# A fused attention and expert layer: the inputs of its head packed into other transfers, and the first products in another order

## What was changed

The identity and x of the first group make up the first transfer alone (320 KB). The second (465.5 KB) holds the query, key, value and router weights with their biases and w1 of four blocks; the third (440.5 KB) the small inputs and the rest of w1; w2 (512 KB) has a transfer of its own. Their issuers and the waits ahead of the issues stay. On TensorE the set-up products wait for the second transfer, with 11 keep_warm products ahead of them in place of 9; the row products and the first lead products go by halves of the group. ScalarE makes w1_hi ahead of the copies of x, and takes over the copy of the second half of xT from VectorE. VectorE waits for the second transfer ahead of bqk, and for the third ahead of the logits.

```diff
-WARM = 9
+WARM = 11
...
 A_ID = GT
-A_Q = A_ID + P
+A_W = A_ID + P
+A_Q = 0
 A_BQ = A_Q + D
 A_BK = A_BQ + 1
 A_K = A_BK + 1
 A_ROW = A_K + D
-A_W = A_ROW + VW
-
-
-
-L_ROW = QUAD * P
+A_W1 = A_ROW + VW
+
+
+
+L_ROW = 0
...
-        set_up, set_up_late = ps_hid[QUAD - 1], ps_hid[QUAD - 2]
+        set_up, set_up_late = ps_hid[QUAD - 1], ps_b
...
             sp.dma_start(first_in[:], first_d).then_inc(first_landed, 16)
 
             sp.wait_ge(first_landed, 16)
-            sp.dma_start(weights[:], weights_d).then_inc(weights_in, 16)
+            sp.dma_start(third[:], third_d).then_inc(third_landed, 16)
+            sp.dma_start(w2[:], w2_d).then_inc(w2_in, 16)
             sp.dma_start(later[:], later_d).then_inc(later_in, 16)
             sp.dma_start(x_byT[:], xT_d).then_inc(xT_in, 16)
...
             act.activation(g_hi[:], set_up[:, 0:D], ACT.Copy).then_inc(g_hi_ready, 1)
-
+            act.wait_ge(second_landed, 16)
+            w1_early, w1_rest = slice(0, W1_ENDS[0] * P), slice(W1_ENDS[0] * P, E * H)
+            act.activation(w1_hi[:, w1_early], w1_cols(w1_early), ACT.Copy).then_inc(w1_hi_ready, 1)
             act.wait_ge(xT_mm, 1)
             act.activation(xT[0][:, 0:HT, :], xk_first[0], ACT.Copy).then_inc(xT_ready, 1)
             act.activation(xT_hi[:, first(0)], xk_first[0], ACT.Copy).then_inc(xT_hi_ready, 1)
-            act.wait_ge(second_landed, 16)
-            w1_early, w1_rest = slice(0, W1_ENDS[0] * P), slice(W1_ENDS[0] * P, E * H)
-            act.activation(w1_hi[:, w1_early], w1_cols(w1_early), ACT.Copy).then_inc(w1_hi_ready, 1)
-            act.wait_ge(xT_late_ready, 1)
-            act.activation(xT_hi[:, first(1)], xk_first[1], ACT.Copy).then_inc(xT_hi_ready, 1)
             act.wait_ge(setup_mm, 2)
             act.activation(lean_b[:], set_up_late[:, 0:1], ACT.Copy).then_inc(rowb_ready, 1)
-            act.activation(b1_hi[:], second[:, L_B1:L_UNIT], ACT.Copy).then_inc(b1_ready, 1)
-            act.activation(unit_hi[:], second[:, L_UNIT:L_W], ACT.Copy).then_inc(b1_ready, 1)
-            act.activation(b2_parts[:], second[:, L_B2:L_B1], ACT.Copy).then_inc(b2_hi_ready, 1)
-            act.wait_ge(weights_in, 16)
+            act.wait_ge(xT_mm, 2)
+            act.activation(xT[0][:, HT:, :], xk_first[1], ACT.Copy).then_inc(xT_late_ready, 1)
+            act.activation(xT_hi[:, first(1)], xk_first[1], ACT.Copy).then_inc(xT_hi_ready, 1)
+            act.wait_ge(third_landed, 16)
+            act.activation(b1_hi[:], third[:, L_B1:L_UNIT], ACT.Copy).then_inc(b1_ready, 1)
+            act.activation(unit_hi[:], third[:, L_UNIT:L_W], ACT.Copy).then_inc(b1_ready, 1)
+            act.activation(b2_parts[:], third[:, L_B2:L_B1], ACT.Copy).then_inc(b2_hi_ready, 1)
             act.activation(w1_hi[:, w1_rest], w1_cols(w1_rest), ACT.Copy).then_inc(w1_hi_ready, 1)
             act.wait_ge(u_ready, 1)
             evacuate_keys(0)
             evacuate_route(0)
+            act.wait_ge(w2_in, 16)
             w2_early, w2_late = slice(0, W2_ENDS[0] * D), slice(W2_ENDS[0] * D, NB * D)
-            act.activation(w2_hi[:, w2_early], w2_cols(w2_early), ACT.Copy).then_inc(w2_hi_ready, 1)
+            act.activation(w2_hi[:, w2_early], w2[:, w2_early], ACT.Copy).then_inc(w2_hi_ready, 1)
...
             norm_stats_first(1)
             norm_apply(0, range(0, HT))
-            dve.tensor_tensor(bqk[:], first_in[:, A_BQ:A_BK], first_in[:, A_BK:A_K], ALU.mult).then_inc(bqk_ready, 1)
+            dve.wait_ge(second_landed, 16)
+            dve.tensor_tensor(bqk[:], second[:, A_BQ:A_BK], second[:, A_BK:A_K], ALU.mult).then_inc(bqk_ready, 1)
             norm_apply(0, range(HT, NT))
-            dve.tensor_copy(ident_bf[:], first_in[:, A_ID:A_Q]).then_inc(ident_ready, 1)
+            dve.tensor_copy(ident_bf[:], first_in[:, A_ID:A_W]).then_inc(ident_ready, 1)
             dve.wait_ge(g_hi_ready, 1)
             dve.tensor_tensor(g_lo[:], set_up[:, 0:D], g_hi[:].bitcast(F32), ALU.subtract).then_inc(g_lo_ready, 1)
-            dve.wait_ge(xT_mm, 2)
-            dve.tensor_copy(xT[0][:, HT:, :], xk_first[1]).then_inc(xT_late_ready, 1)
             split_x_first(0)
-            dve.wait_ge(second_landed, 16)
+            dve.wait_ge(third_landed, 16)
             top_logits(0, 0)
             split_x_first(1)
             top_logits(0, 1)
...
+            lead = [(ps_hid[b], slice(b * P, (b + 1) * P)) for b in range(QUAD)]
+
+            def lead_high(h):
+
+
+                wait(pe, xT_hi_ready, h + 1)
+                if h == 0:
+                    wait(pe, g_lo_ready, 1)
+                for acc, w in lead:
+                    pe.matmul(acc[:, first(h)], w1_hi[:, w], xT_hi[:, first(h)], start=h == 0, stop=False)
+
             def lead_hidden():
 
-                lead = [(ps_hid[b][:], slice(b * P, (b + 1) * P)) for b in range(QUAD)]
-
-                wait(pe, rowb_ready, 1)
-                wait(pe, g_lo_ready, 1)
-                for acc, w in lead:
-                    pe.matmul(acc, w1_hi[:, w], cols(xT_hi, 0), start=True, stop=False)
                 key_products(0)
                 for acc, w in lead:
-                    pe.matmul(acc, w1_hi[:, w], cols(xT_lo, 0), start=False, stop=False)
+                    pe.matmul(acc[:], w1_hi[:, w], cols(xT_lo, 0), start=False, stop=False)
                 pe.wait_ge(ident_ready, 1)
                 spread_route(0)
                 wait(pe, w1_lo_ready, 1)
                 for acc, w in lead:
-                    pe.matmul(acc, w1_lo[:, w], cols(xT_hi, 0), start=False, stop=False)
+                    pe.matmul(acc[:], w1_lo[:, w], cols(xT_hi, 0), start=False, stop=False)
...
+            def row_tile(n, t):
+                bank = (ps_a, ps_b)[t // 2]
+                return pe.matmul(bank[:, (t % 2) * SEQ:(t % 2) * SEQ + VW], xT[n % 2][:, t, :], row_w,
+                                 start=True, stop=True)
+
+            def first_rows(h):
+
+                if h == 0:
+                    wait(pe, xT_ready, 1)
+                else:
+
+                    wait(pe, xT_late_ready, 1)
+                for t in range(h * HT, (h + 1) * HT):
+                    part = row_tile(0, t)
+                part.then_inc(rows_mm, 1)
+
             def row_products(n):
 
 
@@ -776,11 +796,7 @@
                     wait(pe, sc_ready, 1)
                 wait(pe, xT_ready, n + 1)
                 for t in range(NT):
-                    if n == 0 and t == HT:
-                        wait(pe, xT_late_ready, 1)
-                    bank = (ps_a, ps_b)[t // 2]
-                    part = pe.matmul(bank[:, (t % 2) * SEQ:(t % 2) * SEQ + VW], xT[n % 2][:, t, :], row_w,
-                                     start=True, stop=True)
+                    part = row_tile(n, t)
...
             keep_warm(WARM)
-            pe.wait_ge(first_landed, 16)
-            wq, wk = first_in[:, A_Q:A_BQ], first_in[:, A_K:A_ROW]
-            pe.matmul(set_up[:, S_G:S_U], wk, first_in[:, A_Q:A_BK], start=True, stop=True)
-            pe.matmul(set_up[:, S_U:S_C], wq, first_in[:, A_BK:A_ROW], start=True, stop=True).then_inc(setup_mm, 1)
+            pe.wait_ge(second_landed, 16)
+            wq, wk = second[:, A_Q:A_BQ], second[:, A_K:A_ROW]
+            pe.matmul(set_up[:, S_G:S_U], wk, second[:, A_Q:A_BK], start=True, stop=True)
+            pe.matmul(set_up[:, S_U:S_C], wq, second[:, A_BK:A_ROW], start=True, stop=True).then_inc(setup_mm, 1)
             transpose_first(0)
             pe.wait_ge(bqk_ready, 1)
             pe.matmul(set_up_late[:, 0:1], ones[:], bqk[:], start=True, stop=True).then_inc(setup_mm, 1)
             keep_warm(1)
             transpose_first(1)
-            pe.wait_ge(roww_ready, 1)
-            row_products(0)
+            first_rows(0)
+            lead_high(0)
+            first_rows(1)
+            lead_high(1)
             lead_hidden()
             quad_gates(0, 0)
...
-        "in_first": np.concatenate([x_rows[:, 0:GT], np.eye(P, dtype=np.float32), wq, b[0:D, None],
-                                    b[D:2 * D, None], wk, rows_w], axis=1),
-        "in_second": np.concatenate([w1[:, 0:QUAD * P], np.broadcast_to(rows_b, (P, VW)), ranks, expert_gates(),
-                                     b2, np.concatenate([b1] * Q), b1.reshape(NB, P).T], axis=1),
-        "in_weights": np.concatenate([w1[:, QUAD * P:], w2], axis=1),
+        "in_first": np.concatenate([x_rows[:, 0:GT], np.eye(P, dtype=np.float32)], axis=1),
+        "in_second": np.concatenate([wq, b[0:D, None], b[D:2 * D, None], wk, rows_w, w1[:, 0:QUAD * P]], axis=1),
+        "in_third": np.concatenate([np.broadcast_to(rows_b, (P, VW)), ranks, expert_gates(), b2,
+                                    np.concatenate([b1] * Q), b1.reshape(NB, P).T, w1[:, QUAD * P:]], axis=1),
+        "in_w2": w2,
         "in_later": np.concatenate([decay_mask(), x_rows[:, GT:]], axis=1),
```

(29 more changed lines are left out.)

## What the kernel has to compute

```python
xn = _layernorm(x)
# attention
q, k, v = jnp.split(xn @ W_qkv.T + b_qkv, 3, axis=-1)
M = jnp.where(idx[:, None] >= idx[None, :], ALPHA ** diff, 0.0)
scores = jnp.einsum('bqd,bkd->bqk', q, k) / dim_sqrt * M
attention = scores @ v
# experts: the one with the highest logit
routed_idx = jnp.argmax(x_flat @ router_w.T + router_b, axis=-1)
h = jax.nn.relu(x_flat @ w1 + b1)          # for each expert, 32 wide
y = jax.nn.relu(h @ w2 + b2)
out = x + attention + y_all[routed_idx, jnp.arange(n)]
```

## Where the time went without the edit

| what | value |
|---|---|
| time, median of 3 runs | 84.36 us (84.33 to 84.36) |
| time of the profiled execution | 84.31 us |
| span of the profiled execution | 82.5 us |
| TensorE busy | 77.5 us, 94% of the span |
| VectorE, ScalarE, GpSimd busy | 58.8, 35.6, 21.2 us |
| first_in, 529.5 KB, issue to landing | 3.2 us |
| second, 440.5 KB, issue to landing | 4.1 us |
| weights, 768 KB, issue to landing | 6.2 us |
| granted TensorE clock, all of the span | 1.00 |

### Profiler output for the unedited kernel

How to read it: one execution, slowest core, us unless ns; L and a number is a source line. 1 busy time by engine, 2 the same in 40 slices (tenths; PEclk the granted TensorE clock), 3 DMA queues, 4 the chain that set the end, 5 groups by cost and what they waited for, 6 DMA issues and landing times.

```text
span 82.5 us, 1306 instructions
## 1 busy us (share of the span) xinstructions
PE 77.5 (94%) x443; PEld 62.4 (76%) x443; DVE 58.8 (71%) x186; ACT 35.6 (43%) x76; POOL 21.2 (26%) x28
## 2 busy tenths in 40 slices
PE   5969999999999999999999999999999999999950
PEld 5957877866897669759877678769877688599940
DVE  0098997999899879963899769806994099169040
ACT  6016498818900496609002695336004861190000
POOL 2042528238920650060002530320003300600000
PEclk9999999999999999999999999999999999999999
DMA  1879991000000000030000000030000000300003
GB/s 31 271 254 373 397 407 83 0 4 8 0 0 0 0 0 0 0 127 12 0 0 0 0 0 0 0 127 0 0 4 8 0 0 0 127 0 0 0 0 127
DMA packets 1446, 4.87 MB, mean 59 GB/s; under 512 B 160, under 2 KB 416, under 8 KB 1312
## 3 DMA queue, kind: packets, MB, share of 16 engines
q1 hardware_dynamic: 1296, 4.34, 14.1%
q10 hardware_dynamic: 144, 0.45, 1.8%
HBM read 3.75 MB, written 1.05 MB: 58 GB/s over the span
## 4 chain that ended last, share of the span: by engine, by line
PE 88%; DMA 4%; DVE 3%; DVEq 1%; issue 0%
PE ps_hid L672 8%; PE ps_hid L674 8%; PE ps_hid L673 8%; PE ps_y L729 8%; PE ps_y L731 7%; PE ps_y L730 7%; PE ps_hid L702 4%; DMA first_in<-in_first 4%; PE ps_b L782 3%; PE ps_a L782 3%; PE ps_b L820 2%; PE ps_t L834 2%; PE ps_a L816 2%; PE ps_t L831 2%; PE ps_t L763 2%; PE ps_hid L691 1%
## 5 line engine op out<-in xcount | busy, mean ns | idle before, releaser
L450 DVE SCALAR_TENSOR_TENSOR hid_lo<-ps_hid,unit_rest,hid_hi 128x512 fp32r<-128x512 f32 x32 | 22.5, 744 | 11.1 <-ACT hid_hi L366 11.1
L366 ACT ACTIVATE hid_hi<-ps_hid 128x512 fp32r<-128x512 f32 x32 | 16.5, 609 | 6.3 <-PE ps_hid L702 6.3
L672 PE MATMUL ps_hid<-xT_hi,w_hi 128*128 128x512 f32 x28 | 11.5, 411 | 0.0
L674 PE MATMUL ps_hid<-xT_hi,w_lo 128*128 128x512 f32 x28 | 11.1, 395 | 0.0
L673 PE MATMUL ps_hid<-xT_lo,w_hi 128*128 128x512 f32 x28 | 11.0, 394 | 0.0
L729 PE MATMUL ps_y<-hid_hi,w_hi 128*128 128x512 f32 x24 | 10.3, 429 | 0.0
L731 PE MATMUL ps_y<-hid_lo,w_hi 128*128 128x512 f32 x24 | 9.5, 396 | 0.0
L730 PE MATMUL ps_y<-hid_hi,w_lo 128*128 128x512 f32 x24 | 9.5, 394 | 0.0
L318 POOL TENSOR_TENSOR sc_lo<-sc,sc_hi 128x512 fp32r<-128x512 f32 x4 | 5.2, 1290 | 13.9 <-ACT sc_hi L393 13.9
L388 ACT ACTIVATE route<-ps_t 128x512 fp32r<-128x512 f32 x3 | 1.8, 600 | 14.3 <-PE ps_t L794 14.3
L295 POOL TENSOR_TENSOR rstd<-var_eps,minus_half 128x4 f32<-128x4 f32 x3 | 3.0, 1011 | 14.3 <-DVE var_eps L465 14.3
(11 more groups left out here) (147 smaller groups left out, 165.6 us busy)
## 6 DMA issues: line engine op xcount, KB each, us to landing
x_byT<-in_xT SPq DMA_DIRECT2D x1, 1024.0 KB, 10.2
later<-in_later SPq DMA_DIRECT2D x1, 896.0 KB, 8.0
weights<-in_weights SPq DMA_DIRECT2D x1, 768.0 KB, 6.2
outT_d<-outT SPq DMA_DIRECT2D x3, 256.0 KB, 2.3
first_in<-in_first SPq DMA_DIRECT2D x1, 529.5 KB, 3.2
second<-in_second ACTq DMA_DIRECT2D x1, 440.5 KB, 4.1
outT_d<-outT SPq DMA_DIRECT2D x2, 128.0 KB, 1.9
```

The lines of the kernel that those rows point to most:

```text
L366: act.activation(hid_hi[:, b, :], hid_bank(k), ACT.Relu).then_inc(hid_hi_ready, 1)
L450: dve.scalar_tensor_tensor(hid_lo[:, b, :], hid_bank(k), unit_rest[:, b, 0:1].bitcast(F32), hid_hi[:, b, :].bitcast(F32), ALU.max, ALU.sub ...
L672: pe.matmul(acc, w1_hi[:, w], cols(xT_hi, g), start=True, stop=False)
L674: pe.matmul(acc, w1_lo[:, w], cols(xT_hi, g), start=False, stop=False)
```

## Measured

The edit cost 1.6% of the run time.

The changed kernel takes 85.69 us (median of 6 runs, 85.50 to 85.98) against 84.37 us before (84.33 to 84.44): the ratio is 1.0159, with an interval of 1.0144 to 1.0174. It is slower by 1.3 us. The profiled execution is the slowest of the six, at 85.98 us; its span is 84.2 us against 82.5.

A forecast was written before the change was run, and what follows sets the result against it. The prediction took the head to be bound by a chain from the first transfer through VectorE to the transposes, then TensorE. Its gains and losses summed to 0.1 us less: 84.25 us, between 83.75 and 84.80.

The forecast's parts named there:

- x lands near 3.3, 0.65 us earlier: First transfer, 40% smaller: half of its 3.24 us goes with size, 0.65 us; first normalised tiles ready near 5.4.
- The second transfer lands at 5.6 to 6.1, as it no longer queues behind so much of the first: Transfer feeding the set-up products: before near 6.36; about 0.65 us less queueing, but 25 KB longer; lands 5.6 to 6.1.
- the strongest way to a loss: Third transfer contends with second, landing at 6.4; transposes, ranking, values 0.4 to 0.6 us later; 84.75 us; slower by over 0.2%: 0.33.
- Set-up costs half a microsecond ahead of the transposes: TensorE's head: set-up from 5.85 puts the transposes at about 6.35, hardly later than 6.27.
- ScalarE's copies make the row products 0.3 us late: ScalarE's head: three small copies and the 0.63 us w1 copy precede its x copies; first row products about 0.3 us later.
- The halves give the key products back 0.15 us: TensorE's head: first hidden products by halves between row products; key products begin near 9.6 instead of 9.75.
- The ranking comes 0.2 us later and has 0.36 us of slack: VectorE's ranking: about 0.2 us later, but its end at 11.03 had 0.36 us of slack before the route products at 11.39.
- That part of the prediction: Behind the head: the kernel is 94% TensorE, its work left alone; whatever shifts the head's end moves the kernel's end.

## Looking back

### Why the prediction was wrong

The prediction was 84.25 us, a small gain; measured were 85.69, a loss of 1.3 us and outside the range. The main cause of the loss is the wait that the new packing adds, together with an order of the head that has no room for it. The set-up products, which stand first in TensorE's order, now need the second transfer, and that landed at 6.38 us, where the first had landed at 3.98. With the second transfer issued at 1.17 instead of 2.26 us, by SyncE (and two warm-up products fewer, so that TensorE was free), the kernel took 84.82 us, 1.0044 of the kernel before instead of 1.0159: about 1.0 us of the 1.3 hung on that landing. With the new transfers and the old order of the head, where the second landed just as late, the ratio was 1.0041: about 1.0 us hung on the order, too. So the late landing with the old order, or the new order with the early landing, costs 0.3 to 0.4 us, and both together 1.3.

Step by step:

- "x lands near 3.3, 0.65 us earlier": wrong. It was taken that half of the transfer's 3.24 us goes with its size. 320 KB landed 3.1 us after their issue (2.9 to 3.1 in four traces), 529.5 KB 3.2 to 3.5: in the changed kernel's trace VectorE began 0.12 us earlier than before. (With 0.65 us the first tile would have been ready near 5.6, not 5.4, since it was ready near 6.2 before; nothing else hung on that.) The other terms could not be paid out of this one.
- "The second transfer lands at 5.6 to 6.1, as it no longer queues behind so much of the first": wrong, and enough to turn the sign: with the old order of the head this landing alone made a loss of 0.35 us by the ratio. It took 4.12 us, as before (4.1), and 4.0 to 4.1 in the two other traces in which ScalarE issued it: no gain from the smaller first transfer shows. Whether the third transfer, issued at 3.87, kept it back is not shown. As the strongest way to a loss the prediction named just this landing, 6.4, but priced it at 84.75 us. With the old order of the head that price was about right (84.50 to 85.12 us); with the new one it was too little by 0.9.
- "Set-up costs half a microsecond ahead of the transposes": mis-sized. From 6.42 to the transposes at 7.29 it took 0.87 us. The first two of its products took 422 and 583 ns each, against 276 before. The granted clock is 1.00 in the rows of both, the 2.4 GHz level; in the changed kernel TensorE had been without work for 0.36 us before them, in the kernel before it had come straight from the warm-up products. That rest alone does not explain it: with the new order and the old transfers they came straight from the warm-up products too, and took 422 ns each. What slowed them is not settled.
- "ScalarE's copies make the row products 0.3 us late": the mechanism was right, the size wrong, since it was reckoned from a set-up at 5.85. With the same transfers and the old order of copies the row products began at 8.33, in the changed kernel at 8.73, and at 7.49 before. So the w1 copy ahead of the copies of x costs 0.40 us once set-up is late; with the early second transfer the row products began at 7.57.
- "The halves give the key products back 0.15 us": right in direction by itself. With the order alone, and set-up fed by the first transfer, the key products began at 9.54 against 9.75 in an execution of 84.56 us. But the lead products of the first half now stand ahead of the row products of the second, and so ahead of the ranking: its first comparison began at 9.62 in that trace, and at 9.37 before. The route products, which wait for its end, began at 11.43 against 11.39, and the gain was gone.
- "The ranking comes 0.2 us later and has 0.36 us of slack": wrong in the new order. In the changed kernel the ranking ended 1.58 us later than before, the key products began 1.12 later, and so 0.46 was asked of 0.36. The route products began 0.15 us behind the ranking's end, and 1.89 behind the key products, where it was 1.64 before and with the old order: 0.25 us lost. The path also runs on to the values and the first scores, which the sum did not count. On it VectorE's subtraction on b2_parts grew from 0.28 to 0.85 us, and TensorE waited 0.43 us for the values. In the changed kernel it ran from 13.06 to 13.91 while GpSimd subtracted the keys from 13.03 to 13.77; before, it had ended at 11.76, ahead of GpSimd's start at 11.91. With the old order and the new transfers it had ended at 12.59, ahead of GpSimd's start at 12.61, and took 0.28 us. With the subtraction put behind the values it still took 0.74 us, and the ratio was 1.0129 instead of 1.0159, with intervals that overlap: at most a small part of the loss.

The sum from the traces, at the first output product, 1.58 us late: the transfers alone give 0.72, and the order on top of them 0.86. With the new order and the early second transfer that product is 0.42 late; the 0.44 between 0.72 plus 0.42 and the 1.58 is about the size of the 0.40 that the w1 copy costs when set-up is late. The product of the third group is 1.57 late, so the head's loss is still whole two groups on: there TensorE rests nowhere long enough to take it in. That part of the prediction held.

The new order with the old transfers took 85.76 us in one traced execution, 84.56 in another, and 85.56 to 85.69 in three without a trace. The slower trace showed the same collision at another place: one normalised tile took 1.29 us instead of 0.34, while GpSimd's subtraction on w1 ran. With ScalarE's w1 copy put back, so that GpSimd began at 8.22 instead of 7.09, the time was 84.78 us and none was near 85.6. In the changed kernel's trace GpSimd's subtraction on w1 begins only at 8.49, and with the early second transfer at 7.32, both behind the last tile, so this place costs nothing there.

The Trainium skill, "SBUF — State Buffer", section "Who interferes with whom", says that a VectorE instruction in a two-port mode contends with GpSimd, and one with two SBUF inputs with a GpSimd instruction that reads SBUF, and that the order of issue decides who is blocked, in the two-port modes for the whole of the other's instruction. The traces agree: the tile ended at 8.47, 0.08 us after GpSimd's instruction, which had begun first, b_parts 0.14 us after it, and the value copies, with one input in PSUM, kept their 0.41 us while GpSimd was busy.

### What to carry to other kernels

Before moving data to a later transfer, find its first reader in the order of each engine: what stands behind that reader waits too, even if its own data came earlier. A smaller transfer is hardly an earlier one here: read from the trace how the landing goes with size, and try to move the issue before the bytes. Two changes that cost little each can cost much together, when one takes away the room that would have hidden the other. When work moves in time, look at which VectorE and GpSimd instructions on SBUF now run side by side.

### What the runs showed of the hardware that was not expected

- A transfer of 320 KB took 2.9 to 3.1 us to land, and one of 529.5 KB 3.2 to 3.5, at the same place in the program. One of 465.5 KB issued 0.43 us behind the first took 3.8 us, and no delay of the first shows (VectorE began at 3.86, and at 3.67 to 3.88 in the three other traces with the same first transfer).
- A VectorE subtraction of 32x128 took 0.28 us alone (two traces) and 0.74 to 0.85 beside a GpSimd subtraction (six); a 128x128 normalisation 0.34 us alone and 1.29 beside one. As far as two traces show, a shift of 0.2 us decided over the latter, and over 1 us of the kernel's time.
